# Holding the stores of batch 0 until the first weight matrix of the third pair has landed

## The chip, the cores and the metric

The kernel runs on one core of one Trainium2 chip. Its time is the device time of one execution in microseconds (us); a median of several executions is what counts. The engines are TensorE (PE, with its weight loads shown as PEld), VectorE (DVE), ScalarE (ACT), GpSimd (POOL) and SyncE (SP). SP issues nearly all loads; POOL and SP issue the stores of the result.

## The reference, cut to what matters

Two batches of 512 tokens with 1024 features go through a quantized product and then through a mixture of experts. The arithmetic is float32.

```
x = x + matmul(fake_quant(layernorm(x)), fake_quant(ctx))        # batch of 512 x 1024, ctx 1024 x 1024
h = layernorm(x)
scores = softmax(concat(h, ratio) @ gate_w + gate_b)             # three experts
top_val, top_idx = top_k(scores, 2)                              # the first token chooses for its batch
for i in 0, 1:
    e = top_idx[batch, token 0, i]
    x = x + top_val[i] * (act_e(h @ w1[e] + b1[e]) @ w2[e] + b2[e])   # act is tanh, gelu or silu by e
```

So each batch uses two of the three experts, and there are four pairs of a batch and an expert. w1[e] and w2[e] are 1024 x 1024 float32, 4.19 MB each.

## The kernel before, in words

Everything lives in on-chip memory; the tokens of a batch are four tiles of 128 rows in `xres`. After the quantized product of both batches come the four pairs, p = 0 and 1 for batch 0, p = 2 and 3 for batch 1. The "third pair" is p = 2.

A pair has two stages. In the first (L1480) PE forms h @ w1 in eight steps f of 24 matmuls each; a float32 product is made of three matmuls, of a high and a low part of each side. In the second (L1459) PE forms the product with w2 in seven block products i = 0 to 6 (a table `PRODUCTS`), two tiles j each, with sums of blocks made by DVE ahead of some of them. Of a pair's 11 weight quarters, the first four are w1's, numbers 4 to 10 are w2's and its sums.

A quarter of w1 or w2 comes in by two transfers of 512 KB, each into one of eight slots of `raw`, so that a pair loads every slot twice: w1 first, then w2. `load_w1` and `load_w2` run on SP; each transfer adds 16 to the slot's semaphore `raw_in[slot]`. ACT copies a landed transfer into `w_hi` (L588), DVE subtracts to get `w_lo` (L892), and only then may PE use it and SP fill the slot again. The order on each engine is written out by hand. SP's own order in a pair is: wait for the expert number of the pair (DVE, L863), quarters 0 and 1 of w1 (four transfers), the bias row `b2row` (512 KB), quarters 2 and 3 of w1, then four quarters of w2.

The first step of a pair, f = 0, needs quarters 0 and 1, both halves, in order of k. For the third pair the expert number is known only late in the second pair, since the router of batch 1 is worked out between the block products of that pair; SP stands in front of it and then issues at once.

`result` on DVE (L989) adds a finished block product into `xres`. When pair 1 has run, batch 0 is done, and `store_results` writes it out: four products (1, 4, 5, 6) complete a 128 x 512 piece of two tiles each, so there are eight stores of 256 KB. For batch 0 they stand at the end of POOL's program, each behind a wait for its piece (`y2_done`, L266), followed by one wait for all of them; for batch 1 they stand at the end of SP's. POOL has no other work after its four tiles of h for batch 1 (L412).

Of the kernel before, what the change touches and what calls it, by code (L numbers as in the profile page):

```python
# [10 lines left out]
TOP_K = 2  # L11
# [10 lines left out]
RAW = 8  # L22
# [48 lines left out]
def build(nc, x, ctx_in, s1, z1, s2, z2, gate_w, gate_b, w1, b1, w2, b2, out):  # L71
# [8 lines left out]
    with ExitStack() as st:  # L80
# [12 lines left out]
        def sem(name):  # L93
            return st.enter_context(nc.semaphore(name))
# [87 lines left out]
        raw_in = [sem(f"raw_in{i}") for i in range(RAW)]  # L182
# [76 lines left out]

        def store_results(eng, b):  # L260

            for i in (1, 4, 5, 6):
                _, _, _, first, half = PRODUCTS[i]
                for j in range(2):
                    eng.wait_ge(y2_done, 2 * NP * (TOP_K * b + TOP_K - 1) + 2 * i + j + 1)
                    t, c = b * TT + first + j, half * H  # L266
                    eng.dma_start(out_v[t, :, c:c + H], xres[:, t, c:c + H]).then_inc(out_done[b], 16)
            eng.wait_ge(out_done[b], 16 * 2 * TT)

        @block.sync  # L270
        def _(sp):
# [48 lines left out]
            for p in range(PAIRS):  # L320
# [9 lines left out]
                for q in range(4):  # L330
                    load_w2(p, q, e)
            store_results(sp, 1)

        @block.gpsimd
        def _(pool):
# [133 lines left out]
            for t in range(TT):  # L469
                second_h_tile(t)  # L470
            store_results(pool, 0)

        @block.scalar
# [1065 lines left out]
```

## Time and profile before

| | |
|---|---|
| median of 3 runs | 414.28 us (413.91 to 414.58) |
| profiled execution, its own time | 415.11 us |
| its span | 413.4 us |
| PE busy | 388.9 us, 94% of the span |
| DVE, ACT, POOL busy | 331.2, 202.7, 66.5 us |
| DMA | 52.82 MB, of which 4.19 MB are written |
| chain that ended last | PE 80%, POOL 6%, DMA 5%, DVE 5% |

The span is that of the profiled execution, from its first to its last instruction on the engines; the 1.71 us between it and that execution's own time lie around it. The chain is followed back from the last instruction, and says which engine or transfer each stretch of the time hung on. The granted clock of PE stands at its full level in all 40 slices of the page.

### The profile page before, as it was taken

How to read it: one execution, taken by the hardware profiler on the slowest of the kernel's cores; microseconds unless marked ns; L12 is line 12 of the kernel's file. 1: busy time of each engine (PE TensorE's matmuls, PEld its weight loads, DVE VectorE, ACT ScalarE, POOL GpSimd, SP SyncE). 2: the span in 40 equal slices, each digit the busy share in tenths (PEclk: the TensorE clock that was granted, in tenths of full speed). 3: DMA queues.
4: the chain of work that ended last, by engine and by line, in shares of the span. 5: the costliest groups of instructions: out<-in, count | busy, mean ns of one | idle time of the engine just before them, and what ended most of it. 6: DMA issues, size and time to landing. Idle time of an engine off the chain costs nothing.

```text
span 413.4 us, 5327 instructions
## 1 busy us (share of the span) xinstructions
PE 388.9 (94%) x1925; PEld 306.2 (74%) x1932; DVE 331.2 (80%) x514; ACT 202.7 (49%) x260; POOL 66.5 (16%) x88
## 2 busy tenths in 40 slices
PE   0598888999999999999999999999999999999996
PEld 0244553788888888888888887888888888888885
DVE  4989758697979896678699968796797965958973
ACT  3757776625254744462627337152576332525720
POOL 3778860035000000034011111000000000000000
PEclk9999999999999999999999999999999999999999
DMA  8992007970000868300001199600027671000112
GB/s 293 415 407 107 3 0 261 381 225 0 0 2 2 271 210 280 103 0 1 2 0 52 23 363 392 239 2 0 0 98 259 200 238 72 2 0 1 53 51 101
DMA packets 23325, 52.82 MB, mean 128 GB/s; under 512 B 1760, under 2 KB 1792, under 8 KB 23296
## 3 DMA queue, kind: packets, MB, share of 16 engines
q1 hardware_dynamic: 22592, 50.34, 34.3%
q0 software_dynamic: 640, 2.10, 1.3%
q8 instruction: 15, 0.25, 0.2%
q14 instruction: 14, 0.11, 0.1%
q10 hardware_dynamic: 64, 0.02, 0.0%
HBM read 48.26 MB, written 4.19 MB: 127 GB/s over the span
## 4 chain that ended last, share of the span: by engine, by line
PE 80%; POOL 6%; DMA 5%; DVE 5%; issue 2%; SPq 1%; ACT 0%; POOLq 0%; DVEq 0%; ACTq 0%
PE ps L1480 41%; PE ps L1459 34%; DMA raw<-in_L_ffn_w_dram 3%; DMA raw<-in_ctx_dram 2%; PE ps L1254 2%; POOL ctxq L393 1%; PE ps L1296 1%; POOL hbuf L420 1%; POOL ctxu L387 1%; PE ps L1282 1%; POOL q L401 1%; DVE bn L743 1%; POOL h_rstd L374 1%; DVE ctxu_dve L763 1%; PE ps L1317 0%
## 5 line engine op out<-in xcount | busy, mean ns | idle before, releaser
L588 ACT ACTIVATE w_hi<-raw 128x1024 fp32r<-128x1024 f32 x88 | 88.4, 1053 | 46.0 <-DVE raw L923 23.3
L892 DVE TENSOR_TENSOR w_lo<-raw,w_hi 128x1024 fp32r<-128x1024 f32 x88 | 103.5, 1219 | 5.0 <-ACT w_hi L588 4.8
L1480 PE MATMUL ps<-hT_hi,w_hi 128*128 128x512 f32 x256 | 100.2, 391 | 1.0 <-DVE w_lo L892 1.0
L1480 PE MATMUL ps<-hT_hi,w_lo 128*128 128x512 f32 x256 | 99.6, 389 | 0.0
L1480 PE MATMUL ps<-hT_lo,w_hi 128*128 128x512 f32 x256 | 99.6, 389 | 0.0
L1459 PE MATMUL ps<-w_hi,a_hi 128*128 128x512 f32 x224 | 87.6, 391 | 0.0
L1459 PE MATMUL ps<-w_hi,a_lo 128*128 128x512 f32 x224 | 87.2, 389 | 0.0
L1459 PE MATMUL ps<-w_lo,a_hi 128*128 128x512 f32 x224 | 87.2, 389 | 0.0
L681 ACT ACTIVATE act_f<-ps,b1T 128x512 f32<-128x512 f32 x32 | 22.1, 690 | 109.7 <-PE ps L1480 109.7
L1480 PEld LDWEIGHTS ps<-hT_hi,w_hi 128*128 128x128 f32 x256 | 48.1, 188 | 11.8 <-DVE w_lo L892 1.6
L1480 PEld LDWEIGHTS ps<-hT_hi,w_lo 128*128 128x128 f32 x256 | 48.0, 188 | 10.0
L1480 PEld LDWEIGHTS ps<-hT_lo,w_hi 128*128 128x128 f32 x256 | 48.1, 188 | 9.8
L989 DVE SCALAR_TENSOR_TENSOR xres<-ps,gate,xres 128x512 f32<-128x512 f32 x56 | 40.3, 747 | 11.0 <-PE ps L1459 11.0
L1459 PEld LDWEIGHTS ps<-w_hi,a_lo 128*128 128x128 f32 x224 | 42.1, 188 | 8.8
L1459 PEld LDWEIGHTS ps<-w_hi,a_hi 128*128 128x128 f32 x224 | 42.1, 188 | 8.6
L927 DVE TENSOR_TENSOR a_lo<-act_f,a_hi 128x256 fp32r<-128x256 f32 x32 | 15.2, 475 | 41.5 <-ACT a_hi L685 41.5
L1459 PEld LDWEIGHTS ps<-w_lo,a_hi 128*128 128x128 f32 x224 | 42.1, 188 | 8.6
L1254 PE MATMUL ps<-ctxq,q1T 128*128 128x512 bf16 x121 | 31.6, 392 | 4.7 <-POOL ctxq L393 2.5
L1254 PEld LDWEIGHTS ps<-ctxq,q1T 128*128 128x128 bf16 x128 | 10.8, 99 | 19.0 <-issue 4.9
L743 DVE BATCH_NORM_STATS2 bn<-xres 128x6 f32<-128x512 f32 x32 | 20.4, 679 | 5.5 <-DMA xres<-in_x_dram 5.4
L412 POOL TENSOR_SCALAR b2row<-xres,h_rstd,h_shift 128x1024 f32<-128x1024 f32 x4 | 8.8, 2196 | 95.6 <-DVE xres L974 76.5
L616 ACT ACTIVATE a_hi<-act_f 128x1024 fp32r<-128x1024 f32 x16 | 16.9, 1056 | 7.8 <-PE ps L1459 7.8
(150 smaller groups left out, 389.9 us busy)
## 6 DMA issues: line engine op xcount, KB each, us to landing
raw<-in_L_ffn_w_dram SPq DMA_DIRECT2D x64, 512.0 KB, 5.6
raw<-in_ctx_dram SPq DMA_DIRECT2D x16, 512.0 KB, 12.4
xres<-in_x_dram SPq DMA_DIRECT2D x8, 512.0 KB, 11.1
b2row<-in_L_ffn_b_dram SPq DMA_DIRECT2D x4, 512.0 KB, 6.6
out_dram<-xres POOLq DMA_DIRECT2D x8, 256.0 KB, 6.5
out_dram<-xres SPq DMA_DIRECT2D x8, 256.0 KB, 2.0
small<-in_L_xattn_x_scale_dram ACTq DMA_DIRECT2D x2, 0.0 KB
small<-in_L_xattn_x_zp_dram ACTq DMA_DIRECT2D x2, 0.0 KB
```

The lines of the kernel that those rows point to most:

```text
L374: then(G.tensor_tensor(h_rstd[:, col], h_var[:, col], neg_half[:, 0:1], ALU.pow))
L412: G.tensor_scalar(b2row[:], xres[:, i, :], h_rstd[:, i:i + 1], h_shift[:, i:i + 1], ALU.mult, ALU.add).then_inc(h_ready, 1)
L588: nc.scalar.activation(w_hi[n % SLOTS][:, 2 * c:2 * c + 2, :], region(q)[:, 2 * c:2 * c + 2, :], ACT.Copy).then_inc(w_hi_ready, 1)
L616: nc.scalar.activation(dst[:], src, ACT.Copy).then_inc(late_hi_ready, 1)
L681: nc.scalar.activation(act_f[:, f, :], ps[:, G1_BANK + f % 2, :], EXPERT_ACT[ee], bias=bias)
L743: last = V.bn_stats(bn[:, n, c, :], src[:, c * H:(c + 1) * H])
L892: V.tensor_tensor(w_lo[n % SLOTS][:, 2 * c:2 * c + 2, :], region(n % QUARTERS)[:, 2 * c:2 * c + 2, :], w_hi[n % SLOTS][:, 2 * c:2 * c + 2, ...
L927: V.tensor_tensor(a_lo[f // TT][:, f % TT, :], act_f[:, f, 0:2 * P], a_hi[f // TT][:, f % TT, :].bitcast(F32), ALU.subtract).then_inc(a_lo ...
L989: V.scalar_tensor_tensor(out=xt, in0=ps[:, bank + j, :], scalar=gate[:, p * TT + t:p * TT + t + 1], in1=xt, op0=ALU.mult, op1=ALU.add).the ...
L1254: T.matmul(ps[:, ATT_BANK[b][t] + c, :], q1T[b][:, k, t * P:(t + 1) * P], ctxq[b][:, k, c * H:(c + 1) * H], start=k == 0, stop=False)
L1459: last = T.matmul(ps[:, bank + j, :], a[slot][:, k, tok], v[w][:, k, :], start=fresh and n == 0, stop=n == 3 * TT - 1, skip_group_check=True)
L1480: last = T.matmul(ps[:, G1_BANK + f % 2, :], w[q % SLOTS][:, k % TT, fs], h[:, k, :], start=n == 0, stop=n == 3 * KT - 1)
```

## The change

`store_results` for batch 0 gets eight waits in front of its first store: one for each slot of `raw`, until its semaphore has counted seven transfers. A slot's seventh transfer is w1 of the third pair: two of `ctx` at the start, two each in pairs 0 and 1, then this one. The stores of batch 1 are as before, and so is every other engine's program.

```diff
         def store_results(eng, b):
 
+            if b == 0:
+                for slot in range(RAW):
+                    eng.wait_ge(raw_in[slot], 16 * (2 + 2 * TOP_K + 1))
             for i in (1, 4, 5, 6):
                 _, _, _, first, half = PRODUCTS[i]
                 for j in range(2):
```

The end of POOL's program before: the tile of h in `b2row`, then the eight stores of `xres`, then the wait for all of them.

```order
L379 TENSOR_SCALAR h_shift<-mvh,h_rstd 128x1 [waits pool_step]
L412 TENSOR_SCALAR b2row<-xres,h_rstd,h_shift 128x1024 [waits h_rstd_ready,b2_used]
L412 TENSOR_SCALAR b2row<-xres,h_rstd,h_shift 128x1024 [waits h_rstd_ready,hT_ps] x3
L267 DMA out_dram<-xres 128x512 [waits y2_done] x8
L80 UNCONDITIONAL_BRANCH [waits out_done0]
```

The same place with the change (its line numbers are three higher from here on).

```order
L382 TENSOR_SCALAR h_shift<-mvh,h_rstd 128x1 [waits pool_step]
L415 TENSOR_SCALAR b2row<-xres,h_rstd,h_shift 128x1024 [waits h_rstd_ready,b2_used]
L415 TENSOR_SCALAR b2row<-xres,h_rstd,h_shift 128x1024 [waits h_rstd_ready,hT_ps] x3
L270 DMA out_dram<-xres 128x512 [waits raw_in5,raw_in4,raw_in6,raw_in3,raw_in7,raw_in2,y2_done,raw_in1,raw_in0]
L270 DMA out_dram<-xres 128x512 [waits y2_done] x7
L80 UNCONDITIONAL_BRANCH [waits out_done0]
```

No instruction has moved against another on any engine; the first store waits for all eight slots too, and the seven behind it stand in the same queue.

## Rows read from the trace of the kernel before

**Rows 1.** The page: busy time, share of the span, instructions of PE.
```profile
PE 388.9 (94%) x1925; PEld 306.2 (74%) x1932; DVE 331.2 (80%) x514; ACT 202.7 (49%) x260; POOL 66.5 (16%) x88
```

**Rows 2.** Waits of PE from 100 us to the end: total, times, longest.
```profile
PE ps L1480 <- DVE w_lo L892: 1.0, 1, 1.0
```

**Rows 3.** Timeline of PE around that wait: start, duration, line, idle before.
```profile
249.39 0.39 PE L1480 MATMUL ps<-hT_hi,w_lo 128*128 128x512 f32 x1
250.75 0.50 PE L1480 MATMUL ps<-hT_hi,w_hi 128*128 128x512 f32 x1 [0.97 <-DVE w_lo L892]
...
252.24 0.39 PE L1480 MATMUL ps<-hT_hi,w_hi 128*128 128x512 f32 x1
```

**Rows 4.** The chain that ended last: start, duration, what it hung on.
```profile
236.94 11.36 DMA raw<-in_L_ffn_w_dram
...
250.75 39.73 PE ps L1480 x174
290.49 38.08 PE ps L1459 x168
...
410.20 0.75 DVE xres L989
```

**Rows 5.** Timeline of ACT, the third pair: transfers 1 and 4, activation f = 0.
```profile
239.78 1.06 ACT L588 ACTIVATE w_hi<-raw 128x1024 fp32r<-128x1024 f32 x1 [3.58 <-DMA raw<-in_L_ffn_w_dram]
...
248.38 1.06 ACT L588 ACTIVATE w_hi<-raw 128x1024 fp32r<-128x1024 f32 x1 [3.00 <-DMA raw<-in_L_ffn_w_dram]
...
255.27 0.47 ACT L685 ACTIVATE a_hi<-ps,b1T 128x256 fp32r<-128x256 f32 x1
```

**Rows 6.** Timeline of POOL: the issues of the stores of batch 0.
```profile
217.28 1.34 POOL L267 DMA_DIRECT2D out_dram<-xres  x2 [9.37 <-DVE xres L989]
235.96 1.20 POOL L267 DMA_DIRECT2D out_dram<-xres  x2 [17.34 <-DVE xres L989]
240.68 0.54 POOL L267 DMA_DIRECT2D out_dram<-xres  x1 [3.52 <-DVE xres L989]
...
251.66 1.20 POOL L267 DMA_DIRECT2D out_dram<-xres  x2 [9.70 <-DVE xres L989]
```

**Rows 7.** The tile out_dram, from 235 to 265 us: issue to landing.
```profile
DMA to landing us min/median/max: 5.7/6.8/7.2
```

**Rows 8.** Timeline of SP: first four transfers of w1, first and third pair.
```profile
63.31 2.18 SPq L284 DMA_DIRECT2D raw<-in_L_ffn_w_dram  x4
...
235.23 2.07 SPq L284 DMA_DIRECT2D raw<-in_L_ffn_w_dram  x4
```

**Rows 9.** Timeline of ACT, the first pair: transfers 1 and 4.
```profile
67.21 1.06 ACT L588 ACTIVATE w_hi<-raw 128x1024 fp32r<-128x1024 f32 x1 [2.83 <-DMA raw<-in_L_ffn_w_dram]
...
71.55 1.06 ACT L588 ACTIVATE w_hi<-raw 128x1024 fp32r<-128x1024 f32 x1 [0.29 <-DMA raw<-in_L_ffn_w_dram]
```

**Rows 10.** Stretches: us, PE busy, granted clock, DMA share, GB/s.
```profile
64.00:69.00 5.00, 3.95 (x19) 1.00 0.86 295
236.00:241.00 5.00, 5.00 (x23) 1.00 0.87 224
...
252.00:258.00 6.00, 6.00 (x28) 1.00 1.05 398
```

**Rows 11.** Timeline of DVE: block sum t3, and what follows to the third block product.
```profile
264.20 2.29 DVE L905 TENSOR_TENSOR raw<-raw 128x2048 f32<-128x2048 f32 x1 [2.95 <-DMA raw<-in_L_ffn_w_dram]
...
286.17 0.43 DVE L927 TENSOR_TENSOR a_lo<-act_f,a_hi 128x256 fp32r<-128x256 f32 x1 [2.30 <-ACT a_hi L685]
...
291.61 0.43 DVE L927 TENSOR_TENSOR a_lo<-act_f,a_hi 128x256 fp32r<-128x256 f32 x1 [3.43 <-ACT a_hi L685]
...
297.18 1.22 DVE L965 TENSOR_TENSOR a_lo<-act_f,a_hi 128x1024 fp32r<-128x1024 f32 x1
```

## The prediction

> **What bounds the kernel now.** I began with the busy times of the page: PE works for 94% of the span [rows 1], so a change that leaves PE's instructions alone can only win where PE stands still. The next view was therefore the list of what PE waited for, from 100 us on, where the pairs run. The reader sees one line in it, one wait of 1.0 us, for the low part of a weight quarter [rows 2]. The third view, PE's timeline at that place, gives the wait its size: a matmul of f = 0 of the third pair starts at 249.39, the next at 250.75, and after the gap the first few come slowly [rows 3]. The fourth, the chain that ended last, says what stood behind it and what comes after: a transfer of w1 until 248.38, the copy of ACT and the subtraction of DVE, and from 250.75 on pieces of PE alone, one upon the other, up to the last addition of DVE at 410.20 [rows 4]. So whatever is taken from this one gap is taken from the end, and nothing else after 250.75 is to be won.
>
> **Size of the gap.** PE's undisturbed pace is 38.08 us for 168 matmuls, 0.2267 us from start to start [rows 4]. From 249.39 to 252.24 there are seven such steps [rows 3]: 2.85 us instead of 7 x 0.2267 = 1.59. The gap with its slow start after it costs 2.85 - 1.59 = 1.26 us. That is more than the 1.0 us of the list of waits.
>
> **Who is late.** The late transfer is the fourth of w1, the second half of quarter 1. ACT starts on it at 248.38 [rows 5] and PE goes on at 250.75, 2.37 us later. Without a wait PE would have started at 249.39 + 0.23 = 249.62, so the gap is gone if this transfer has landed by 249.62 - 2.37 = 247.25, 1.13 us earlier. SP issued the four from 235.23 on [rows 8]; the fourth had therefore taken 248.38 - 235.23 = 13.15 us from the first issue. Beside it, POOL had issued two stores from 235.96, one at 240.68 and one right behind it [rows 6], 4 x 0.262 = 1.05 MB, each taking 5.7 to 7.2 us to land [rows 7]. All four lie inside the time of the late transfer.
>
> **What the change removes.** These four stores leave that stretch. How much earlier the fourth transfer lands isn't in the trace as such, and I bound it by three neighbours.
> - From below: only the first two stores count, since the other two may fall in behind it. 0.524 MB at 398 GB/s, the rate of a full stretch [rows 10], are 1.32 us. Nothing in the change can make w1 later: nothing is put into a queue before the eight transfers have landed, so zero is a bound that only a store without any effect would reach.
> - In the middle: all four, by bytes: 1.05 / 0.398 = 2.64 us.
> - From above: the first pair. There the same four transfers, the same bias row behind them and the same quarters after that are issued with no store about. They are issued from 63.31 and ACT starts on the fourth at 71.55 [rows 8, 9], 8.24 us after the first issue, against 13.15: 4.91 us. The rates agree: in a like stretch of five microseconds 295 GB/s moved there, and 224 in the third pair [rows 10], though the stores' bytes are included in the second.
>
> I take the upper one, being the same work: the fourth lands near 235.23 + 8.24 = 243.5. But even the lowest positive one, 248.38 - 1.32 = 247.06, is before 247.25. So the gap goes as a whole, and the gain is 1.26 us wherever in these bounds the truth lies; only with no effect of the stores is it 0.
>
> **What is late next.** Where the gap was, PE would go on at its pace. Its step f = 2 would start two steps of 24 matmuls after 245.54 (249.39 less 17 matmuls), at 256.42, and needs the activation of f = 0. This ends at 255.27 + 0.47 = 255.74 [rows 5] even if ACT gains nothing from the earlier transfers; there remain 0.68 us, so no new wait comes from there.
>
> **What the change adds.** Eight waits on POOL, in front of its first store. Behind them in POOL's queue stand only the eight stores and the wait for their landing; no engine waits for these, and `xres` of batch 0 isn't written again. The eight slots are full when w1 and the bias row, 4.72 MB, have come in. By the first pair's pace, 1.48 MB by 69.00 (5.69 us after the first issue) and 398 GB/s afterwards, that is 235.23 + 5.69 + 3.24 / 0.398 = 249.1. The six stores ready by then are issued from about 249 on, the last two at about 251.7 as before. They land long before the end. What they meet is w2 of the third pair. The DMA engines have no pause there, so all that counts is the bytes ahead of w2's quarters 1 and 2, on which DVE's block sum t3 waits until 264.20 [rows 11]. Before, six of the eight stores were already ahead of them; now it is eight. The two that had gone out at 217.28 into an empty machine [rows 6] are new: 0.524 / 0.398 = 1.32 us, so that t3 starts at about 265.5. Cover for that is the idle time of DVE afterwards, 2.30 + 3.43 = 5.73 us before the low part for the third block product is made, which ends at 297.18 + 1.22 = 298.40 [rows 11]. PE starts this product at 290.49 + 48 x 0.2267 = 301.37 [rows 4], and 1.26 us earlier with the change, at 300.11. So t3 may be late by 5.73 + (300.11 - 298.40) = 7.4 us before PE waits at all. The added cost is 0, and it is 1 us per us beyond that cover.
>
> One rule speaks against the change. The Trainium skill (DMA: Bandwidth & Descriptors, on queues, rings and completion order) says that each DMA engine takes turns between the queues that have work, packet by packet. By that rule a burst of eight stores would take turns with w2 as the four did with w1. By the first pair's comparison the trace agrees that a store in flight holds up a load that was issued near it. By the rule alone the sum would be the same, since the stores' bytes bound what they can take.
>
> **The sum.** The profiled execution took 415.11 us, 413.4 of them span. 415.11 - 1.26 + 0 = 413.85. It lies 0.83 above the median of the runs, 414.28; against that median the forecast is 414.28 - 1.26 = 413.02, or 413.0.
>
> **The rivals.**
> - *The gap stays or comes back in part.* The fourth transfer may be late for other reasons: its own queue holds the bias row and quarter 2 right behind it, and the machine was busy 0.87 of the time at only 224 GB/s [rows 10]. Against it: the first pair has the same queue and lands in 8.24 us. Or the gap is larger in a profiled execution than in one that isn't. With no effect 414.28, with half of it 413.65; I set this rival at 414.1.
> - *The held stores slow w2 until PE waits at the third block product.* For it: mixed with stores the machine moved only 224 GB/s for a while [rows 10]. If 2.1 MB of stores and as many bytes of w2 went at that rate, 4.19 MB would take 18.7 us instead of 10.5, 8.2 more, and with the 1.32 of above t3 would be 9.5 us late: DVE's low part would end at 298.40 + 9.5 - 5.73 = 302.2, PE would start the third product 0.8 us later than before, and the time would be 415.1. It decides from a delay of 301.37 - 298.40 + 5.73 = 8.7 us on (below that some gain is left). Against it: from 252 to 258, with the last two stores in flight beside w2, the machine moved 398 GB/s [rows 6, 10]; the slow stretch was the start of the loads, where the first pair is slow too.
> - *The change does not hold the stores.* The count could be met too early; counting the loads in the code (two of `ctx`, two in each of two pairs, one more) gives seven, so it isn't. 414.28.
>
> **How the numbers follow.** Forecast, gap gone as a whole: 0.68, its own range 412.6 to 413.4 (the gain may differ by 0.1 from the 1.26, and three runs before lay within 0.4 of their median). Gap stays or half stays: 0.18. Held stores slow w2: 0.10. No holding: 0.02. What I don't see, slower: 0.02. About 0.2%, 0.83 us, is what a measurement of this kernel can tell from no change. Faster by more: the forecast but for a little, 0.66. Slower by more: the second rival with a delay of t3 from 9.5 us on, 0.06, and the unseen, 0.08 together. Same: the rest, 0.26. The range from 412.5 to 414.4 takes in the forecast and the first rival up to no effect at all; what lies outside is the second rival and some of the tails, under 2 in 10.
>
> **What would show it.** In the changed kernel's trace: no wait of PE for DVE's L895 (892 before) in f = 0 of the third pair; ACT on the fourth transfer between 243.5 and 247.1; the first store of POOL at about 249, its releaser a transfer of w1; t3 starting one to two us later than 264.20 with no wait of PE before the end; the span near 412.1. The forecast is wrong if the fourth transfer still lands after 247.25, if PE waits for ACT at f = 2, or if PE waits at the third block product.

## The result, and the profile after

The changed kernel took 413.78 us, the median of 22 executions (413.04 to 414.71), beside 414.86 for 22 of the kernel before. The ratio is 0.9978, with a 95% interval from 0.9968 to 0.9988: faster by 0.91 us, between 0.50 and 1.33. Forecast were 413.0, with a range of 412.6 to 413.4 if the gap goes as a whole, and a gain of 1.26.

The page of the changed kernel: busy times, and the chain that ended last by engine.

```profile
PE 389.7 (95%) x1932; PEld 306.3 (74%) x1932; DVE 330.4 (80%) x514; ACT 202.6 (49%) x260; POOL 68.0 (17%) x88
...
PE 85%; POOL 7%; DVE 3%; DMA 2%; issue 1%; SPq 0%; ACT 0%; POOLq 0%; DVEq 0%
```

The list of PE's waits from 100 us on, which had one line [rows 2], is empty. The chain of the changed kernel, from the last block products of pair 1 to the end (start, duration, what it hung on):

```profile
231.25 13.85 PE ps L1462 x60
245.09 43.52 PE ps L1483 x192
288.61 38.08 PE ps L1462 x168
326.69 43.52 PE ps L1483 x192
370.21 38.09 PE ps L1462 x168
...
408.33 0.75 DVE xres L992
```

No transfer stands in this stretch any more; before, it came back to a transfer of w1 [rows 4]. The third pair's first stage now takes 43.52 us, as long as the fourth pair's (326.69).

One measure is used from here on, because it leaves the start of the program out: the time from SP's first issue of w1 for the third pair to the last addition of DVE. Before it was 410.20 - 235.23 = 174.97 [rows 4, 8]. After, SP's row is

```profile
234.63 2.07 SPq L287 DMA_DIRECT2D raw<-in_L_ffn_w_dram  x4
```

and the time 408.33 - 234.63 = 173.70. The difference is 1.27 us. The spans differ by more, 413.4 against 411.5, since the first 235 us went 0.60 us faster in the second execution; that part belongs to no edit.

ACT in the changed kernel: the fourth transfer of w1, and the activation of f = 0.

```profile
243.07 1.06 ACT L591 ACTIVATE w_hi<-raw 128x1024 fp32r<-128x1024 f32 x1 [0.29 <-DMA raw<-in_L_ffn_w_dram]
...
252.07 0.47 ACT L688 ACTIVATE a_hi<-ps,b1T 128x256 fp32r<-128x256 f32 x1
```

The fourth is taken up 243.07 - 234.63 = 8.44 us after the first issue, where it had been 13.15 [rows 5, 8]. The stores, on POOL, are all issued in one go:

```profile
252.37 4.53 POOL L270 DMA_DIRECT2D out_dram<-xres  x8 [45.06 <-DMA raw<-in_L_ffn_w_dram]
```

They then meet w2. SP's last issue of a load that t3 waits for stands just ahead of them:

```profile
251.35 0.89 SPq L287 DMA_DIRECT2D raw<-in_L_ffn_w_dram  x2
```

The block sum t3 on DVE waits longer, 7.05 us instead of 2.95 [rows 11]:

```profile
265.04 2.29 DVE L908 TENSOR_TENSOR raw<-raw 128x2048 f32<-128x2048 f32 x1 [7.05 <-DMA raw<-in_L_ffn_w_dram]
```

It starts 30.41 us after SP's first issue, where it was 28.97. The stretches of the changed kernel (us, PE busy, granted clock, DMA share, GB/s):

```profile
235.40:240.40 5.00, 5.00 (x24) 1.00 0.88 299
236.00:241.00 5.00, 5.00 (x24) 1.00 0.98 342
241.00:248.00 7.00, 7.00 (x33) 1.00 1.00 353
248.00:252.00 4.00, 4.00 (x20) 1.00 1.05 397
```

The first of them lies as far behind SP's first issue as 236 to 241 did before. In it 299 GB/s moved, without the stores, against 224 with them [rows 10]; the first pair had 295. Between 236 and 241 itself the loads were 0.6 us further on than before, so its 342 is not the figure to set beside 224.

### The profile page after: what moved, and what is told of

Its sections match the earlier page's. It is cut to its first block, busy times and chain, and to the rows that moved or that the text cites. A ratio compares the mean times of both kernels' runs of the same rounds, so it can differ in the third digit from the quotient of the medians.

```text
span 411.5 us, 5338 instructions
## 1 busy us (share of the span) xinstructions
PE 389.7 (95%) x1932; PEld 306.3 (74%) x1932; DVE 330.4 (80%) x514; ACT 202.6 (49%) x260; POOL 68.0 (17%) x88
## 4 chain that ended last, share of the span: by engine, by line
PE 85%; POOL 7%; DVE 3%; DMA 2%; issue 1%; SPq 0%; ACT 0%; POOLq 0%; DVEq 0%
PE ps L1483 42%; PE ps L1462 37%; PE ps L1257 2%; DMA xres<-in_x_dram 2%; POOL ctxq L396 2%; DVE bn L746 1%; PE ps L1299 1%; POOL hbuf L423 1%; POOL q L404 1%; POOL ctxu L390 1%; PE ps L1285 1%; POOL q_rstd L369 1%; POOL h_rstd L377 1%; PE ps L1188 0%; PE ps L1320 0%
## 5 line engine op out<-in xcount | busy, mean ns | idle before, releaser
L1257 PE MATMUL ps<-ctxq,q1T 128*128 128x512 bf16 x128 | 33.3, 393 | 3.7 <-POOL ctxq L396 2.5
## 6 DMA issues: line engine op xcount, KB each, us to landing
raw<-in_ctx_dram SPq DMA_DIRECT2D x16, 512.0 KB, 13.3
```

Source lines behind the costliest of these rows:

```text
L1257: T.matmul(ps[:, ATT_BANK[b][t] + c, :], q1T[b][:, k, t * P:(t + 1) * P], ctxq[b][:, k, c * H:(c + 1) * H], start=k == 0, stop=False)
```

## The experiments

### Both kernels again

No edit.

before_again. 

> The kernel before once more, for a second trace of the gap and for the scatter of a ratio of a kernel to itself. Theory (the gap of f = 0 in the third pair is there in every execution, and its size is what the first trace shows): one wait of PE for w_lo of about 1.0 us, 1.26 us with the slow start behind it, the fourth transfer taken up by ACT 12.5 to 13.5 us after SP's first issue; ratio 1.000 within 0.001. Rival (the gap's size differs from execution to execution and the first trace was at its upper end, which would explain a measured gain of 0.91 to 1.08 instead of 1.26): a gap of 0.5 to 1.0 us in this trace.

after_again. 

> The changed kernel once more. Theory (the gap goes as a whole): ratio 0.9970, 1.26 us; no wait of PE from 100 us on, PE's time from the first matmul of the third pair to the end within 0.05 us of the first trace of it. Rival (the gain was partly chance in the first 70 us, where the two profiled executions differ by 0.6 us): ratio 0.9978 or nearer to 1, with the same trace from there on.

Measured: the kernel before against itself 0.9996 (0.9975 to 1.0017), the changed one 0.9981 (0.9965 to 0.9997), the rival's ratio, with the theory's 0.9970 inside the interval. The second trace of the kernel before has the same gap: 409.31 - 234.30 = 175.01 us. The second of the changed kernel has 173.71 and no wait of PE. So in these four traces the gap and its removal repeat to 0.05 us, while SP's first issue for the third pair came at 235.23 and 234.30 in the two traces of the kernel before.

### Which stores matter

free_1_4, half of the change:

```diff
             for i in (1, 4, 5, 6):
+                if b == 0 and i == 5:
+                    for slot in range(RAW):
+                        eng.wait_ge(raw_in[slot], 16 * (2 + 2 * TOP_K + 1))
```

> Only the stores of products 5 and 6 wait for w1 of the third pair; those of product 1 (at 217 us) and product 4 (two stores, issued about when w1 is) go out as before. Theory (stores in flight beside the first four transfers are the cause, and half of the bytes make about half of the delay): ACT takes up the fourth transfer about 10 to 11 us after SP's first issue instead of 13.15 or 8.44; that is before 12.0, so no wait of PE, ratio 0.997. Rival (the first two stores alone do the damage, since they are issued ahead of the third and fourth transfer): 12 us or more, a gap of 0.5 to 1.26 us stays, ratio 0.9985 to 1.000.

free_1_5, with the other half in flight:

```diff
-            for i in (1, 4, 5, 6):
+            for i in (1, 5, 4, 6):
+                if b == 0 and i == 4:
+                    for slot in range(RAW):
+                        eng.wait_ge(raw_in[slot], 16 * (2 + 2 * TOP_K + 1))
```

> The stores of product 5 go out as before (at 240.7 us, after the first four transfers have been issued), those of products 4 and 6 wait for w1 of the third pair. Same bytes in flight as with product 4 free, but issued later. Theory (what counts is whether a store is issued ahead of or among the loads; product 4 alone cost 12.01 - 8.44 = 3.6 us of the fourth transfer's landing, product 5 the remaining 1.1): ACT takes up the fourth transfer 9.0 to 10.0 us after SP's first issue, no wait of PE, ratio 0.9975. Rival (by bytes, each two stores cost the same): 10.5 to 11.5 us.

SP's first issues and ACT's fourth transfer, with the stores of product 4 in flight (free_1_4):

```profile
235.43 2.08 SPq L287 DMA_DIRECT2D raw<-in_L_ffn_w_dram  x4
```
```profile
247.44 1.06 ACT L591 ACTIVATE w_hi<-raw 128x1024 fp32r<-128x1024 f32 x1 [1.78 <-DMA raw<-in_L_ffn_w_dram]
```

and with those of product 5 (free_1_5):

```profile
235.27 2.07 SPq L287 DMA_DIRECT2D raw<-in_L_ffn_w_dram  x4
```
```profile
243.56 1.06 ACT L591 ACTIVATE w_hi<-raw 128x1024 fp32r<-128x1024 f32 x1 [0.25 <-DMA raw<-in_L_ffn_w_dram]
```

12.01 and 8.29 us after the first issue. Four traces of the changed kernel have 8.20 to 8.51. So the same bytes cost 3.57 us when they are issued among the four loads, and nothing when they come 3.4 us behind the last of them. Together the four stores cost 4.71, so 1.14 us come only when both halves are out. Neither half alone shows in the list of PE's waits: SP's issue to the end is 173.84 with product 4 in flight, 0.13 us more than without a gap, and 173.71 with product 5. The ratios are 0.9989 (0.9969 to 1.0008) and 0.9972 (0.9961 to 0.9983). My expectation for product 4, 10 to 11 us, missed: 12.01 is the rival's landing, though its gap of 0.5 us or more did not come. For product 5 both the theory's 9 to 10 and the rival's 10.5 to 11.5 were too high.

### The same stores in SP's own queue

sp_among: SP issues the two stores of product 4 between transfers 2 and 3 of w1; POOL holds the others.

```diff
                 load_w1(p, 0, e)
+                if p == TOP_K:
+                    store_results(sp, 0, (4,), first_done)
                 load_w1(p, 1, e)
...
-            store_results(pool, 0)
+            store_results(pool, 0, (1, 5, 6))
```

> The two stores of product 4 are issued by SP, in its own queue, between the second and the third transfer of w1; all others of batch 0 wait on POOL for w1 of the third pair. SP waits about 0.5 us for product 4 and needs about 0.8 us for the two issues, so transfers 3 and 4 are issued about 1.2 us later by that alone. Theory (a store beside the loads costs 3.6 us because it is a write to device memory amid reads, whatever its queue): ACT on the fourth transfer 8.44 + 3.6 = about 12 us after SP's first issue, up to 13 with the later issue. Rival (it is POOL's queue and its taking turns that cost so much; in SP's own queue a store costs its bytes, 1.3 us): 9.8 to 11 us, no wait of PE, ratio 0.997 to 0.998.

SP's issues and ACT's fourth transfer in this kernel:

```profile
236.36 0.95 SPq L290 DMA_DIRECT2D raw<-in_L_ffn_w_dram  x2
237.35 0.94 SPq L272 DMA_DIRECT2D out_dram<-xres  x2
238.48 1.25 SPq L290 DMA_DIRECT2D raw<-in_L_ffn_w_dram  x2
```
```profile
246.68 1.06 ACT L597 ACTIVATE w_hi<-raw 128x1024 fp32r<-128x1024 f32 x1 [0.30 <-DMA raw<-in_L_ffn_w_dram]
```

10.32 us after the first issue: 1.88 more than without stores, of which about 1 us is the later issue of transfers 3 and 4. That is the rival's landing; that POOL's queue costs more by taking turns is not shown by it. Two stores of product 4 cost about 1 to 2 us in SP's queue and 3.57 in POOL's, issued within 0.3 us of the same place. No wait of PE; 173.71 us; ratio 0.9984 (0.9967 to 1.0001).

### Twice the suspected cause

double: from the kernel before, each store of products 4 and 5 is followed by a second one into a scratch array.

```diff
                     eng.dma_start(out_v[t, :, c:c + H], xres[:, t, c:c + H]).then_inc(out_done[b], 16)
+                    if b == 0 and i in (4, 5):
+                        eng.dma_start(extra[t, :, c:c + H], xres[:, t, c:c + H]).then_inc(extra_done, 16)
...
```

> The kernel before, with each of the four stores of products 4 and 5 issued twice, the second time into a scratch array: 1.05 MB more beside w1 of the third pair. Theory (the gap is the stores' doing): the fourth transfer lands 2.6 us later (by bytes) to 4.7 us later (by what the first four cost) than before, 15.7 to 17.9 us after SP's first issue, and all of it is gap: 3.9 to 6.0 us instead of 1.27, ratio 1.006 to 1.011. Rival (the late transfer has another cause that holding the stores only moved): gap within 0.5 us of 1.27, ratio 1.000 to 1.001.

The ratio is 1.0138 (1.0112 to 1.0164, from four executions), 5.7 us slower, above the forecast. The fourth transfer is taken up at 251.39, 16.29 us after SP's first issue at 235.10, within the forecast; the gap is longer than that alone makes it. ACT's row of it, PE's timeline and the stretches in this kernel:

```profile
251.39 1.06 ACT L594 ACTIVATE w_hi<-raw 128x1024 fp32r<-128x1024 f32 x1 [4.67 <-DMA raw<-in_L_ffn_w_dram]
```
```profile
249.29 0.40 PE L1486 MATMUL ps<-hT_hi,w_lo 128*128 128x512 f32 x1
253.76 0.79 PE L1486 MATMUL ps<-hT_hi,w_hi 128*128 128x512 f32 x1 [4.07 <-DVE w_lo L898]
```
```profile
250.00:251.00 1.00, 0.00 (x0) 1.00 1.03 297
251.00:252.00 1.00, 0.00 (x0) 0.90 0.83 217
252.00:253.00 1.00, 0.00 (x0) 0.50 1.08 369
...
257.00:258.00 1.00, 1.00 (x4) 0.50 1.06 389
...
259.00:260.00 1.00, 1.00 (x6) 1.00 1.02 408
```

The reader is to see the granted clock, which is the number behind the bracket: PE stood still from about 249.7, its granted clock fell to 0.50, the 1.2 GHz level, and was back at the full 2.4 only after 258. SP's issue to the last addition is 415.47 - 235.10 = 180.37 us, 6.67 more than without a gap: 4.2 of waiting, and 2.4 of matmuls at half pace. So the stores cause the gap, since doubling them lengthens it as holding them removes it, and a longer gap is dearer than its wait.

### The other side: what the held stores do to w2

hold_w2, no meeting at all, against the changed kernel:

```diff
-                    eng.wait_ge(raw_in[slot], 16 * (2 + 2 * TOP_K + 1))
+                    eng.wait_ge(raw_in[slot], 16 * (2 + 2 * TOP_K + 2))
```

> All stores of batch 0 wait until w2 of the third pair has landed too (count 8 instead of 7), so they meet no load at all. Theory (the meeting with w2 costs nothing, since DVE has idle time behind t3): the same time as the changed kernel, ratio 0.997; t3 starts at about 260 instead of 265.0, 5 us earlier by 2.1 MB at 395 GB/s, and no wait of PE. Rival (the late t3 takes part of the gain somewhere that the trace doesn't show): faster than the changed kernel by 0.2 us or more, ratio 0.9965.

thrice, three times the meeting, against the changed kernel:

```diff
+            if b == 0:
+                for n in range(2):
+                    for i in (1, 4, 5, 6):
...
+                            eng.dma_start(extra[n * TT + t, :, c:c + H], xres[:, t, c:c + H]).then_inc(extra_done, 16)
+                eng.wait_ge(extra_done, 16 * 4 * TT)
             eng.wait_ge(out_done[b], 16 * 2 * TT)
```

> The changed kernel with two more copies of the eight stores of batch 0, into a scratch array, behind the held ones: 6.3 MB instead of 2.1 beside w2 of the third pair. It measures the cover of the block sum t3. Theory (turns: POOL's queue takes half of the machine at most, and its 24 issues take 13.6 us): w2 comes in at 198 GB/s from 252.4 on, t3 starts at about 267, under the 7.4 us of cover, no wait of PE, ratio 0.997 to 0.998. Rival (bytes ahead: the stores go first): t3 starts at about 275.6, 11.4 us later than in the kernel before, PE waits about 4 us at the third block product, ratio 1.006.

The block sum t3, without a meeting (hold_w2):

```profile
260.70 2.29 DVE L908 TENSOR_TENSOR raw<-raw 128x2048 f32<-128x2048 f32 x1 [1.82 <-DMA raw<-in_L_ffn_w_dram]
```

and with 24 stores (thrice), with POOL's issues:

```profile
265.62 2.29 DVE L918 TENSOR_TENSOR raw<-raw 128x2048 f32<-128x2048 f32 x1 [6.54 <-DMA raw<-in_L_ffn_w_dram]
```
```profile
253.56 4.52 POOL L272 DMA_DIRECT2D out_dram<-xres  x8 [45.16 <-DMA raw<-in_L_ffn_w_dram]
258.07 8.50 POOL L279 DMA_DIRECT2D extra<-xres  x16
```

From SP's first issue (235.52 and 235.72) t3 starts after 25.18 and 29.90 us; in the changed kernel it was 30.41. Meeting the stores delays t3 by 5.2 us, though POOL issued them behind the loads that t3 waits for; by bytes, 2.1 MB at 398 GB/s, it would be 5.3. But 4.2 MB more of them don't delay it further. The Trainium skill (DMA: Bandwidth & Descriptors, on queues, rings and completion order) has each DMA engine take turns between the queues that have work; by that rule the loads keep a share of the machine however long POOL's queue is, and this trace agrees. It is a weak test of the rule: the 16 further stores stand behind the eight in POOL's own queue, and took 10.0 to 13.3 us from issue to landing, so the first of them landed after t3 had started. What it excludes is that all the bytes of POOL's queue go first, which was the rival. PE waits in neither kernel, and SP's issue to the end is 173.71 us in both. The ratios are 0.9983 (0.9967 to 0.9999) and 0.9986 (0.9968 to 1.0004). So the cover is there, though its edge of 7.4 us was not reached, and stays untried.

### How large the gap is, and what is missing of it

The kernels without a gap were about 0.9 us faster, not 1.27. The occasions on which these kernels ran were not all on the same chip. Four more traces of the kernel before, no edit:

look_1. 

> One of four more traces of the kernel before. Over all executions so far the kernels without the gap are 0.96 us faster (0.72 to 1.20), and the traced gap was 1.27 us in both traces. Theory (the gap differs between executions, and both traces lay above its mean): among the four traces gaps between 0.3 and 1.9 us, with a mean near 1.0. Rival (the gap is the same in each, and the difference to 0.96 is not in this stretch): four gaps of 1.2 to 1.35 us, the fourth transfer taken up 13.0 to 13.3 us after SP's first issue each time.

look_2. 

> The second of the four traces of the kernel before; as for the first: theory 0.3 to 1.9 us with a mean near 1.0, rival 1.2 to 1.35 us in each.

look_3. 

> The third of the four traces of the kernel before; as for the first: theory 0.3 to 1.9 us with a mean near 1.0, rival 1.2 to 1.35 us in each.

look_4. 

> The fourth of the four traces of the kernel before; as for the first: theory 0.3 to 1.9 us with a mean near 1.0, rival 1.2 to 1.35 us in each.

SP's issue to the last addition took 174.97, 175.29, 174.93 and 175.09 us: gaps of 1.27, 1.59, 1.23 and 1.39. With the first two traces the mean is 1.34. That is nearer to the rival, though two of the four lie above its 1.35; my theory, a mean near 1.0 with the first traces above it, fell. The largest of them, look_2, as the list of PE's waits shows it:

```profile
PE ps L1480 <- DVE w_lo L892: 1.3, 1, 1.3
```

Next the changed program without its effect: the eight waits set to a count that is long met, against the changed kernel.

```diff
-                    eng.wait_ge(raw_in[slot], 16 * (2 + 2 * TOP_K + 1))
+                    eng.wait_ge(raw_in[slot], 16 * 2)
```

met_1. 

> The changed kernel with its eight waits set to a count that has long been met when POOL gets there (two transfers per slot, the ones of ctx): the same instructions as the changed kernel, the same stores in flight as the kernel before. Six traces of the kernel before show a gap of 1.23 to 1.59 us, mean 1.34, while over some 70 executions each the kernels without the gap are 0.96 us faster (0.72 to 1.20). Theory (the missing 0.38 is chance: the start of the program, up to SP's first issue for the third pair, differs by over 1 us from execution to execution): ratio 1.000, the gap of 1.2 to 1.6 us in its trace. Rival (the changed program itself costs about 0.4 us somewhere ahead of the third pair): ratio 1.001.

met_2. 

> The same kernel with waits that are already met, once more, since one run of this kind resolves 0.2% at best: theory, together with the first, 1.000; rival 1.001.

after_3, no edit. 

> The changed kernel for a third time, beside the kernel with met waits on the same chip. Theory: 1.34 us faster than the kernel with met waits and than the kernel before, ratio 0.9968. Rival: 1.34 us faster than the kernel with met waits, but 0.96 than the kernel before, 0.9977.

after_4, no edit. 

> The changed kernel for a fourth time, for the same comparison: theory 0.9968, rival 0.9977 against the kernel before; in its trace no gap, and 173.70 us from SP's first issue for the third pair to the last addition.

Measured: 1.0008 (0.9997 to 1.0018) and 1.0014 (1.0000 to 1.0028) with met waits; 0.9992 (0.9983 to 1.0001) and 0.9987 (0.9971 to 1.0002) for the changed kernel, a smaller gain than theory and rival had (0.9968, 0.9977). On the chip of this occasion the means are 415.30 with met waits (23 executions), 414.20 changed (22) and 414.79 before (35). Changed against met waits it is 1.10 us, with 0.38 to either side: the gap, which in the two traces with met waits was 1.19 and 1.00. PE's wait in the second of them:

```profile
PE ps L1483 <- DVE w_lo L895: 0.7, 1, 0.7
```

Against the kernel before on that chip, met waits cost 0.52 us (0.15 to 0.88), and the changed kernel gains 0.59 (0.26 to 0.91). That speaks for the rival, a cost of the changed program outside the third pair. Chance is not excluded: the kernel before had its lowest mean of five occasions there, and beside all its 152 executions, mean 415.00, met waits cost 0.31, with 0.32 to either side. A last pair of runs takes one wait in place of eight, against the changed kernel:

```diff
-                for slot in range(RAW):
-                    eng.wait_ge(raw_in[slot], 16 * (2 + 2 * TOP_K + 1))
+                eng.wait_ge(raw_in[RAW - 1], 16 * (2 + 2 * TOP_K + 1))
```

hold_one. 

> The changed kernel with one wait in place of eight: POOL waits only for the last slot's transfer of w1 of the third pair, which is issued last. On one chip the kernel with met waits took 0.5 us more than the kernel before (0.2 to 0.8), and the changed kernel 1.1 us less than the one with met waits. Theory (the eight waits, or the place of the program in memory that goes with them, cost some 0.3 to 0.5 us outside the third pair): with one wait the whole gap is gained, ratio 0.9968, 0.2 to 0.4 us faster than the changed kernel was. Rival (that difference is chance, or comes with any change of the program): ratio 0.998 as for the changed kernel. Both: no gap in the trace, 173.70 us from SP's first issue for the third pair to the last addition, POOL's first store within 0.5 us of 18 us after SP's first issue.

hold_one_2. 

> The same kernel with one wait once more, for a narrower interval of the two together: theory 0.9968, rival 0.998.

Both gave 0.9973 (0.9962 to 0.9984 and 0.9959 to 0.9986), 173.71 us from SP's issue to the end, and POOL's stores in the same place, here of the first:

```profile
252.53 4.52 POOL L269 DMA_DIRECT2D out_dram<-xres  x8 [44.73 <-DMA raw<-in_L_ffn_w_dram]
```

The ratio lies between the theory's and the rival's. By means it is 1.20 us faster than the kernel before on that chip (0.86 to 1.54). The kernels with eight waits and no gap in their trace that go out of POOL alone (the changed one, hold_w2, free_1_5 and thrice, 88 executions on four occasions) come to 0.81 (0.62 to 1.00) against 129 of the kernel before. The difference, 0.39, is as large as its uncertainty, and the mean of the one-wait kernel, 414.10, is no lower than that of the others, 413.83 to 414.26; it is the kernel before that was slower on that chip, 415.30. The kept traces show no cost ahead of the third pair either: SP's first issue for it comes at 235.18 us on average in the six traces of the kernel before and at 235.18 in the seven of the kernels just named. These executions themselves average 415.13 and 413.78, 1.34 apart, which is the gap; but so few leave 0.7 us to either side. Whether eight waits cost anything, or where, is left open, and so is whether the gap is smaller in the executions whose trace was not kept. No version tried is shown to be faster than the changed kernel.

## Why the prediction was right or wrong

The main line of the mechanism came out: the stores made the fourth transfer late, and holding them took the gap away. The release of the stores and the two terms of the last sum did not.

- What bounds, who is late: right. The one wait of PE is gone, and nothing took its place up to the end.
- The landing of the fourth transfer: 8.24 us after the first issue forecast, 8.44 measured. The upper bound, the first pair's own row, was the one to take. The bounds by bytes were wrong as a mechanism, and so was the sentence that the stores' bytes bound what they can take: at the start of the loads the cost depended on when a store is issued and in which queue (3.57 us, nothing, and about 1 to 2 for the same 0.52 MB, 1.32 by bytes). Why a store costs a load most there is not shown.
- What is late next: the activation of f = 0 ends at 252.54, and PE never waits for it, as forecast.
- When the stores are released: forecast 13.9 us after SP's first issue (249.1), measured 17.74 (252.37). I had counted w1 and the bias row, 4.72 MB. From 236 to 252 about 5.8 MB moved by the rates of the stretches above; that w2's first quarter, issued meanwhile, came in alongside is my reading of these bytes. The step failed, at no price, because nothing waited for the stores.
- The delay of t3: 1.32 us forecast, 1.44 measured, and covered. The rival of the slowed w2 needed 8.7 us, and fell with that.
- The gap: 1.26 us forecast, 1.27 in the pair of traces, 1.34 as a mean over six traces of the kernel before.
- The sum is where the prediction failed: 413.78 lies outside 412.6 to 413.4, the range for a gap gone as a whole, and it lies inside the wider 412.5 to 414.4 only because that took in no gain at all. The sum set the gain against 414.28, the median of three times. Twenty-two gave 414.86, and 152 executions on five occasions have a mean of 415.0; the three were all in the lower half. That is 0.58 of the 0.76 us between 413.02 and 413.78. My "three runs lay within 0.4 of their median" took three times for the scatter; 22 of the kernel before went from 413.25 to 416.53, and in the traces SP's first issue for the third pair alone lies between 234.2 and 236.4 us. The profiled execution at 415.11, which I put aside as 0.83 too high, would have given 413.85; that one execution lay near the mean of many is luck, and no better reason.
- The gain was the second mis-sized term: 1.08 between the medians, 0.91 by the ratio, 0.81 (0.62 to 1.00) over all kernels with eight waits. Within the third pair nothing is missing in the kept traces, as those of the changed kernel agree to 0.01 us. I had costed the eight waits at nothing with only POOL's queue in view, and the kernel with met waits, 0.15 to 0.88 slower than the kernel before on one chip, points there; the other averages above leave it within chance. Why the gain came out smaller than the gap isn't shown.

## What to carry to other kernels

A store that is off every critical path can still be the thing that the critical path waits for: look at which transfers the late load shares its time with, and take the price from a place of the same kernel where the same load runs alone, not from bytes. Delay the store until that load has landed, and check that the next load has cover: the stores held here were issued behind the loads of t3, and still delayed it by 5.2 us. A gain of a few tenths of a percent needs a base from many executions; for the mechanism, a time measured between two events inside the trace leaves the start's scatter out.

## What the runs showed of the hardware

- Two stores of 256 KB on POOL's queue, issued among four loads of 512 KB on SP's, delayed the last of these by 3.57 us; in SP's own queue by 1.88 with their own issue time in it; issued 3.4 us behind the loads, not at all. In five microseconds from 0.77 us after the first issue on, 219 to 224 GB/s moved in the six traces of the kernel before, and 285 to 299 in the four of the changed one.
- SP's issue of the bias row took 1.01 to 1.11 us in the six traces of the kernel before and 0.34 to 0.52 in the four of the changed one; with two stores just issued on POOL's queue, SP's issuing was slower too.
- A wait of PE of 4.1 us brought its granted clock down to 0.50 (1.2 of 2.4 GHz) and cost 2.4 us more in half-pace matmuls. The wait of 1.0 us in the kernel before left it at 1.00, and of the 1.26 us in all 250.75 - 249.39 - 0.23 = 1.13 were waiting, 0.13 the slower first matmuls.
